# A two-layer perceiver step on eight cores: first queries as three single-pass products, first chunk read in slices, experts in halves, reciprocal of the distances by logarithm

## The edit

1. **Start.** The first context chunk comes in three column slices of 128 (three DMAs of SP, each with its own semaphore), and the three slices of Wk are issued from ACT's queue, each with its own semaphore. x, which stood third on SP's queue, is issued after context chunk 1. PE turns slice 0, then alternates: hi*hi products of slice d, turns of slice d+1, the other products of slice d. Fourteen warm-up products stand ahead of it instead of seven, and three more behind the first turns.
2. **Queries.** ACT and DVE split Wq (4 + 4 instructions of 128x512) and the turned XN; `queries` becomes 16 split products, 48 single-pass matmuls of 128 columns. DVE's norm(0), and PE's turn of XN, stand later: the norm behind the context split of chunk 1, the turn behind the values of chunk 0. ACT does its part of the splitting behind the values of chunk 0, DVE ahead of the key split of chunk 1.
3. **Distances.** a_inv = exp(-ln(denominator)) on ACT for both pairs instead of DVE's reciprocal; DVE multiplies and masks both pairs, POOL none. The activation table chosen after the scan holds ln as well as exp. Two warm-up products ahead of the turns instead of ten.
4. **Experts.** Hidden products, relu, turn, copy, value products, fold, sum and output DMA in two halves each (256 of the 512 columns, or two of the four slots), interleaved; the warm-up products between them are gone.

```diff
             for d in range(KC):
+                src = a["ctx_768"][0, 0:CH, tile_cols(d)].rearrange("(t p) d -> p t d", p=P)
+                sp.dma_start(ctx_in[0][:, :, tile_cols(d)], src).then_inc(ctx_first[d], 16)
+            wide(wkv_raw[:, 1, :, :], a["L0_xattn_Wv"], wv_in)
+            for g in range(1, NCH):
...
-                if g == 0:
-                    for d in range(KC):
-                        sp.dma_start(wkv_raw[:, 0, d, :], a["L0_xattn_Wk"][d * P:(d + 1) * P, :]).then_inc(wk_in, 16)
+                if g == 1:
                     sp.dma_start(X[:, :], a["x"][0]).then_inc(x_in, 16)
...
             for d in range(KC):
+                act.dma_start(wkv_raw[:, 0, d, :], a["L0_xattn_Wk"][d * P:(d + 1) * P, :]).then_inc(wk_in[d], 16)
...
-                    act.wait_ge(wv_in if i else wk_in, 16 if i else 16 * KC)
+                    act.wait_ge(wv_in if i else wk_in[d], 16)
...
+                if g == 0:
+                    act.wait_ge(wq_in, 16)
+                    for k in range(KD):
+                        copy(wq_hi[:, k, :], wq_x0[:, k, :]).then_inc(wq_hi_done, 1)
+                    act.wait_ge(xt_ps, 1)
+                    copy(xt_hi[:, :, :], by_tile(7, KD)).then_inc(xt_ready, 1)
...
+            act.wait_ge(a_ps, ADEN_PS)
+            for pair in PAIRS_OF_TILES:
+                link(act.activation(a_inv[:, pair, :], by_tile(2, KD)[:, pair, :], ACT.Ln))
+                act.activation(a_inv[:, pair, :], a_inv[:, pair, :], ACT.Exp, scale=-1.0).then_inc(ainv_done, 1)
...
                 take_keys_lo(g)
+                if g == 0:
+                    take_context_lo(1)
+                    dve.wait_ge(x_in, 16)
+                    norm(0, X[:, :])
+                    for k in range(KD):
+                        dve.wait_ge(wq_hi_done, k + 1)
+                        low(wq_lo[:, k, :], wq_x0[:, k, :], wq_hi[:, k, :]).then_inc(wq_lo_done, 1)
+                    dve.wait_ge(xt_ready, 1)
+                    low(xt_lo[:, :, :], by_tile(7, KD), xt_hi[:, :, :]).then_inc(xt_lo_done, 1)
...
-            for pair in PAIRS_OF_TILES:
-                dve.reciprocal(a_inv[:, pair, :], by_tile(2, KD)[:, pair, :]).then_inc(ainv_done, 1)
...
                 for m in range(KD):
-                    ins = full_mm(PS[:, 7, tile(m)], lambda k: wq_x0[:, k, tile(m)], lambda k: XT[:, k, :], KD)
+                    ins = split_mm(PS[:, 7, tile(m)], lambda k: wq_hi[:, k, tile(m)], lambda k: wq_lo[:, k, tile(m)],
+                                   lambda k: xt_hi[:, k, :], lambda k: xt_lo[:, k, :], KD)
...
+                    turn_first(0)
+                    stay_warm(3, 7)
+                    for d in range(KC - 1):
+                        pe.wait_ge(cthi_done, d + 1)
+                        pe.wait_ge(w_hi, d + 1)
+                        for m in range(KD):
+                            mm(PS[:, 3 + m, :], wkv_hi[:, 0, d, tile(m)], ct_hi[:, d, cols], d == 0, False)
+                        turn_first(d + 1)
+                        pe.wait_ge(ctlo_done, d + 1)
...
-            stay_warm(7, 4)
-            turn_chunk(0)
+            stay_warm(14, 4)
...
-            stay_warm(10, 1)
+            stay_warm(2, 1)
...
+            expert_hidden(0, 5, range(KD)).then_inc(e_ps, 1)
+            expert_hidden(1, 2, range(KD - 1))
+            turn_hidden(0, 6)
+            expert_hidden(1, 2, range(KD - 1, KD)).then_inc(e_ps, 1)
             pe.wait_ge(eval_in, 16 * GROUPS)
+            pe.wait_ge(e_act, EHT0_DONE)
+            expert_values(0, 7, range(2))
+            turn_hidden(1, 1)
+            expert_values(1, 4, range(2))
+            pe.wait_ge(e_act, EHT1_DONE)
+            expert_values(0, 7, range(2, EPT)).then_inc(e_ps, 1)
+            expert_values(1, 4, range(2, EPT)).then_inc(e_ps, 1)
+            for half, bank in ((0, 0), (1, 3)):
+                pe.wait_ge(e_dve, EY0_DONE + half)
+                mm(PS[0:OWN, bank, 0:D // 2], fold[:, :], e_y[:, HALVES[half]], True, True).then_inc(e_ps, 1)
```

More of the change, by code:

```diff
@@ L95, in perceiver_program @@
         XN = keep("XN", [P, D])
+        xt_at = cursor[0]
         XT = keep("XT", [P, KD, P])
@@ L292, in time_blocks, with tile_cols @@
             return t[:, :].rearrange("p (g k t) -> p g k t", g=GF, t=BLK)
+        def tile_cols(d):
+            return slice(d * P, (d + 1) * P)
         def every_other(t, rows, i):
@@ L461, in _ @@
                 sp.dma_start(e_val[g][:, :, :], values[:, EPT * g:EPT * (g + 1), :]).then_inc(eval_in, 16)
-            sp.wait_ge(x_done, 6)
-            sp.dma_start(out, x_own[:, :]).then_inc(out_done, 16)
-            sp.wait_ge(out_done, 16)
+            for i, half in enumerate(HALVES):
+                sp.wait_ge(x_done, 6 + i)
+                sp.dma_start(out[:, half], x_own[:, half]).then_inc(out_done, 16)
+            sp.wait_ge(out_done, 32)
         @block.gpsimd
@@ L527, in _ @@
             pool.tensor_tensor(X[:, :], X[:, :], bias_out[:, :], ALU.add).then_inc(bias_added, 1)
[L529 to L534, removed]
             inverse_root(5, OWN)
-            pool.wait_ge(x_done, 6)
+            pool.wait_ge(x_done, 7)
         @block.scalar
@@ L607, in _ @@
             for d in range(KC):
+                act.dma_start(wkv_raw[:, 0, d, :], a["L0_xattn_Wk"][d * P:(d + 1) * P, :]).then_inc(wk_in[d], 16)
+            for d in range(KC):
                 take_context_hi(0, (d,))
@@ L1642, in _, with group_mm @@
             pe.wait_ge(e_act, ESELT_DONE)
-            def group_mm(bank, width, lhsT, rhs, slices):
-                for k in range(slices):
+            def group_mm(bank, width, lhsT, rhs, steps, slices):
+                for k in steps:
                     for g in range(GROUPS):
@@ L1649, in group_mm @@
                 return ins
-            group_mm(6, EPT, lambda g, k: e_xt[:, k, :], lambda g, k: e_selt[:, k, tile(g, EPT)], KD).then_inc(e_ps, 1)
-            pe.wait_ge(ekey_in, 16 * KD)
-            group_mm(5, D, lambda g, k: e_xt[:, k, :], lambda g, k: e_key[:, k, tile(g, EPT), :], KD).then_inc(e_ps, 1)
-            stay_warm(3, 7)
-            pe.wait_ge(e_dve, EH_DONE)
-            for i in range(EPT):
-                ins = turn(PS[:, 6, tile(i)], e_h[:, i, :])
-            ins.then_inc(e_ps, 1)
@@ L1659, in _, with expert_hidden @@
-            stay_warm(3, 5)
-            pe.wait_ge(e_act, EHT_DONE)
-            pe.wait_ge(eval_in, 16 * GROUPS)
-            group_mm(7, D, lambda g, i: e_ht[:, i, tile(g, OWN)], lambda g, i: e_val[g][:, i, :], EPT).then_inc(e_ps, 1)
-            stay_warm(4, 5)
-            pe.wait_ge(e_dve, EY_DONE)
-            mm(PS[0:OWN, 0, :], fold[:, :], e_y[:, :], True, True).then_inc(e_ps, 1)
+            def expert_hidden(i, bank, steps):
+                return group_mm(bank, D // 2, lambda g, k: e_xt[:, k, :],
+                                lambda g, k: e_key[:, k, EPT * g + 2 * i:EPT * g + 2 * i + 2, :], steps, KD)
@@ new lines, in turn_hidden, with expert_values @@
+            def turn_hidden(i, bank):
+                pe.wait_ge(e_dve, EH0_DONE + i)
+                for slot in range(2):
+                    ins = turn(PS[:, bank, tile(slot)], e_h[:, 2 * i + slot, :])
+                ins.then_inc(e_ps, 1)
+            def expert_values(half, bank, steps):
+                return group_mm(bank, D // 2, lambda g, i: e_ht[:, i, tile(g, OWN)],
+                                lambda g, i: e_val[g][:, i, HALVES[half]], steps, EPT)
+            group_mm(6, EPT, lambda g, k: e_xt[:, k, :], lambda g, k: e_selt[:, k, tile(g, EPT)], range(KD), KD
+                     ).then_inc(e_ps, 1)
```

106 lines of the change are left out of this document (60 added, 46 removed).

## The program it belongs to

```
x = x + xattn0(layernorm(x), ctx)        # queries x@Wq, keys ctx@Wk, values ctx@Wv, 8 heads of 64, 2048 keys of 384
x = x + gated_scan(layernorm(x))
x = x + chosen_half_attention(layernorm(x))
x = x + xattn1(layernorm(x), ctx, ctx)
q, k, v = split(layernorm(x) @ w_qkv + b_qkv)                    # 16 heads of 32, causal
dot = q @ k.T
scores = dot*dot / (|q|^2 + |k|^2 - 2*dot + 1e-6) + mask
x = x + (softmax(scores) @ v) @ w_out + b_out
sel = sigmoid(xn @ expert_sel.T)                                 # 16 experts of 128
x = x + sum_e sel_e * relu(xn @ keys_e) @ values_e               # xn = layernorm(x)
```

## The kernel as it stood

| what | value |
|---|---|
| time, median of 3 runs | 281.35 us (281.11 to 284.87) |
| profiled execution, its own time | 281.41 us |
| span of its slowest core (core 5) | 279.3 us; the eight cores 276.2 to 279.3 |
| outside of the span | 281.41 - 279.3 = 2.1 us |
| PE busy | 265.8 us of 279.3, 95% |
| DVE, ACT, POOL busy | 46%, 40%, 10% |
| granted TensorE clock, mean of core 5 | 0.993 of 2.4 GHz |

### Profiler output for the unedited kernel

One profiled execution on the slowest core, in us unless ns is written; L12 is line 12 of the kernel. 1 busy time (PEld: TensorE's weight loads), 2 busy tenths in 40 slices (PEclk: granted clock), 3 DMA queues, 4 the chain that ended last, 5 costly groups with the idle time before them and its releaser, 6 DMA issues.

```text
span 279.3 us, 4096 instructions; the slowest of 8 cores (276.2 to 279.3 us)
## 1 busy us (share of the span) xinstructions
PE 265.8 (95%) x1659; PEld 199.7 (72%) x1659; DVE 129.4 (46%) x244; ACT 112.2 (40%) x236; POOL 28.2 (10%) x37
## 2 busy tenths in 40 slices
PE   5799999999999997979989999999999999999995
PEld 4678889888887886868567484546588886848642
DVE  0648254554275776566132953425123533365301
ACT  1529366265445677576125359402032410212000
POOL 1051000000000000000020000495001002020000
PEclk9999999999999999999999999999999999999988
DMA  6997200000004002974899910900069999995000
GB/s 194 288 196 165 70 0 4 1 0 0 2 0 134 16 2 67 260 270 113 261 259 274 308 39 4 239 23 0 0 140 301 139 287 285 251 327 195 2 0 9
DMA packets 22529, 35.81 MB, mean 128 GB/s; under 512 B 3632, under 2 KB 8768, under 8 KB 22512
## 3 DMA queue, kind: packets, MB, share of 16 engines
q1 hardware_dynamic: 22512, 35.57, 46.0%
HBM read 35.50 MB, written 0.07 MB: 127 GB/s over the span
## 4 chain that ended last, share of the span: by engine, by line
PE 84%; DVE 7%; ACT 3%; DMA 3%; issue 1%; SPq 0%; POOL 0%; DVEq 0%; ACTq 0%
PE PS L1129 74%; PE PS L1154 7%; DVE negmax L828 3%; PE PS L1647 3%; DMA wkv_raw<-in_L_xattn_Wk 3%; ACT probs L591 1%; DVE probs_t L838 1%; ACT L672 0%; DVE ot_x L854 0%; SPq L403 0%; ACT c_p L720 0%; DVE bn L784 0%; DVE c_max L1027 0%; DVE wkv_lo L796 0%; DVE c_pt_lo L796 0%
## 5 line engine op out<-in xcount | busy, mean ns | idle before, releaser
L796 DVE TENSOR_TENSOR kst<-PS,kst 64x512 fp32r<-64x512 f32 x32 | 22.1, 689 | 29.1 <-ACT kst L549 28.5
L549 ACT ACTIVATE kst<-PS 64x512 fp32r<-64x512 f32 x32 | 19.0, 594 | 17.7 <-PE PS L1129 17.2
L1129 PEld LDWEIGHTS PS<-ident 128*128 128x128 f32 x146 | 19.7, 208 | 7.9 <-issue 6.0
L479 POOL TENSOR_TENSOR rstd<-var_eps,nhalf 128x1 f32<-128x1 f32 (+1 forms) x6 | 3.3, 550 | 206.3 <-DVE var_eps L786 206.3
L1129 PE MATMUL PS<-ident 128*128 128x128 f32 x146 | 22.3, 299 | 1.6 <-POOL ident L482 1.6
L591 ACT ACTIVATE probs<-PS,negmax 128x512 f32<-128x512 f32 x32 | 21.6, 687 | 4.5 <-DVE negmax L831 4.5
L1129 PE MATMUL PS<-ct_hi,wkv_hi 128*128 128x512 f32 x48 | 20.0, 417 | 1.6 <-DVE wkv_lo L796 1.6
L828 DVE TENSOR_REDUCE negmax<-PS 128x1 f32<-128x1024 f32 x16 | 19.4, 1220 | 2.1 <-PE PS L1129 2.0
L1129 PE MATMUL PS<-ct_hi,wkv_lo 128*128 128x512 f32 x48 | 19.9, 414 | 0.0
L1129 PE MATMUL PS<-ct_lo,wkv_hi 128*128 128x512 f32 x48 | 19.7, 410 | 0.0
L1129 PE MATMUL PS<-wkv_hi,ct_hi 128*128 128x512 f32 x48 | 19.1, 397 | 0.0
(11 more groups left out here) (309 smaller groups left out, 485.7 us busy)
## 6 DMA issues: line engine op xcount, KB each, us to landing
e_val<-in_L_ffn_values SPq DMA_DIRECT2D x4, 1024.0 KB, 12.1
ctx_in<-in_ctx SPq DMA_DIRECT2D x4, 768.0 KB, 6.0
cx<-in_ctx SPq DMA_DIRECT2D x1, 3072.0 KB, 18.4
wq_x<-in_L_xattn_Wq SPq DMA_DIRECT2D x1, 1024.0 KB, 13.8
wo_x<-in_L_xattn_Wo SPq DMA_DIRECT2D x1, 1024.0 KB, 7.3
gwv<-in_L_attn_Wv SPq DMA_DIRECT2D x1, 1024.0 KB, 7.3
gwg<-in_L_attn_Wg SPq DMA_DIRECT2D x1, 1024.0 KB, 14.0
gwo<-in_L_attn_Wo SPq DMA_DIRECT2D x1, 1024.0 KB, 15.9
```

The costliest lines, as they stand in the source:

```text
L479: pool.tensor_tensor(rstd[0:rows, :], var_eps[0:rows, :], nhalf[0:rows, :], ALU.pow).then_inc(norm_rstd, 1)
L549: return act.activation(out_ap, in_ap, ACT.Copy, scale=scale)
L796: return dve.tensor_tensor(out_ap, full, high.bitcast(F32), ALU.subtract)
L1129: return pe.matmul(bank_ap, lhsT, rhs, start=first, stop=last)
```

## A guess before measuring

PE was taken to bound the kernel (84% of the span), with distances bound by DVE's reciprocals and experts by a chain across engines. -4.0 + 1.7 - 1.7 - 3.4 = -7.4 from 281.4 gave 274.0; own range 272 to 276, 8-in-10 range 271.8 to 280.0.

## On the chip

| | before | after |
|---|---|---|
| median of all runs beside each other (10 each) | 281.43 us (280.88 to 285.64) | 274.87 us (274.67 to 276.80) |
| profiled execution, its own time | 281.41 us | 275.13 us |
| span of core 5, the slowest in both | 279.3 us | 273.4 us |
| the eight spans | 276.2 to 279.3 us | 271.7 to 273.4 us |

What follows compares the result with a forecast made beforehand.

Steps and rivals of the forecast that it cites:

- The start: From PE's beginning to the end of chunk 0's keys: slices let products begin at about 9.1 and end at 18.3, not 22.31; -4.0.
- lies beside the products: At the start, per slice: PE has 3.1 us of work, ACT 1.2 and DVE 1.4, so DVE's work was costed as hidden.
- Rival (c): At the start: slices land together or the clock rises late, so the gain is only 1.0; time 277.0, chance 0.12.
- The queries: 48 single-pass products of 128 columns, priced like a turn at 0.11 each: 5.3 us instead of 3.57, +1.7.
- (a): Queries: short products don't run single-pass and take 0.223 each, 10.7 for 48; time 279.4, chance 0.28.
- (b): Queries: the load of weights hides, so products take 0.068 each; time 272.0, chance 0.07.
- What was costed at nothing around it: Around the queries: XN at 27.9, as PE asks for it; splits of Wq and XN ready before PE wants them at 36.5.
- The distances: Reciprocal's start to second pair's maximum: ACT's ln and exp replace DVE's reciprocal, maximum 1.7 earlier; -1.7.
- The experts: First hidden product to output DMA: interleaved halves end at 273.85 against 277.26, -3.4; -4.3 at the full clock.
- Rival (d): Ahead of the turns of a_p: without warm-up products the clock falls to 1.2 GHz, costing 9.8; time 283.8, chance 0.04.

## Afterwards

### Why the prediction was right, and where it was wrong

**The start (-4.0 forecast, -3.2 on core 5): mis-sized.** Place and cause held: first product at 9.37 (9.1 forecast), no row of it 0.44 apart. But 36 products and eight turns were costed at 9.2 with nothing between them; they took 19.11 - 9.37 = 9.74. The third slice's wait for DVE's `wkv_lo` is 0.25 of it (the row at 16.27), the turns are 0.72 instead of 1.0, and the products the other 8.77 instead of 8.2: next to turns they stand up to 0.27 apart. That DVE's part "lies beside the products" failed in the third slice. Rival (c), a gain of only 1.0, is refuted by the start alone: keys at 18.15 to 19.37, where they ended at 20.46 to 22.58. The size on core 5 also hangs on where before's profiled execution put that core, 22.31; the mean over the cores gained 3.0 (21.57 to 18.61).

One reading under it was loose. The prediction called the products 0.44 apart in the earlier trace rows a low granted clock. The busy times by stretch of before, core 5, have 1.00 in the clock's column in that stretch as in a later one:

```profile
12.00:15.00 3.00, 3.00 (x8) 2.32 (x8) 2.34 (x6) 1.95 (x4) 0.44 (x1) 1.00 1.02 345
18.00:21.00 3.00, 3.00 (x15) 2.48 (x14) 0.00 (x0) 0.54 (x1) 1.02 (x6) 1.00 0.88 73
```

At the start the half rate shows in the pitch alone (8 products in 3 us against 15 records later), and that it was the granted clock is not shown.

**The queries (+1.7, measured +1.74): right**, and the two rivals on them are refuted: 0.111, neither 0.223 (a) nor 0.068 (b). The Trainium skill (TensorE: Matmul & The Clock Gate, Back-to-back issue gap) with its some 81 ns is not borne out for these four-byte operands: 0.110 to 0.111 at 64 and 128 columns. The nearest row, a turn, was the right price. A row that tells the load from the columns stood in the trace of before as well, and would have spoken against (b): the 32 records of `probs_t` with `vx`, 64 columns of weights, from 97.31 to 99.21, 0.059 each.

**What was costed at nothing around it held**: XN is done at 28.43 and PE takes it at 28.62 without idle time; ACT's and DVE's splits end at 31.98 and 33.09, some 0.4 and 0.7 later than forecast, and PE wants them at 37.25.

**What was not in the sum: +1.04 between the queries and the choice of rows.** The prediction put this stretch at nothing and asked nothing of the transfers in it. It is tempting to say that an earlier PE overtook cw_q, but the rows don't have it so. SP issues cw_q behind an event of PE (`xo_ps`), 98.7 behind the end of the queries in both kernels (141.2 on core 5 after, 142.7 before), so the transfer moved forward with PE. PE asks for it 119.9 behind the end of the queries, so a transfer of more than 21.2 is waited for. It took 17.6 to 22.4 over the cores before and 16.2 to 22.4 after, and two cores of eight waited each time. That one of them was core 5, the core of the sum, is chance. Core 5 loses 1.24 ahead of cw_q's first turn (121.12 against 119.88 on a core that does not wait) and takes 0.58 of it back behind (71.72 against 72.30), so 0.66. The other 0.37 is a later hand-over from PE to DVE that all kernels with split queries share. Rows of the changed kernel, then of the version with full queries and cw_q first, on core 4:

```profile
165.52 0.65 PE L1182 MATMUL PS<-ident,ggate 128*128 128x128 f32 x4
166.65 0.69 DVE L991 TENSOR_TENSOR gyt<-PS,got 128x512 f32<-128x512 f32 x1 [1.19 <-PE PS L1182]
167.40 3.70 PE L1157 MATMUL PS<-gwo,gyt 128*128 128x512 f32 x8 [0.36 <-DVE gyt L991]
```

```profile
164.02 0.66 PE L1173 MATMUL PS<-ident,ggate 128*128 128x128 f32 x4 [0.15 <-DVE ggate L977]
164.78 0.69 DVE L982 TENSOR_TENSOR gyt<-PS,got 128x512 f32<-128x512 f32 x1 [0.82 <-PE PS L1173]
165.53 3.70 PE L1148 MATMUL PS<-gwo,gyt 128*128 128x512 f32 x8
```

The same four turns are followed by DVE 1.13 after their start instead of 0.76. Cores that do not wait for cw_q take 72.3 from its turn to the choice of rows in every kernel with split queries, 71.95 in every one without, 120 us after the queries and with the same instructions there. (Those that wait, at the full clock, take 71.7 and 71.35.) Why stays open; it was not tried. It makes the split queries' price 1.74 + 0.37 = 2.1, near the 2.2 between the two medians.

**The distances (-1.7, measured -1.79): right.** The maximum of the second pair stands at 249.53, 3.03 behind the denominators (3.1 forecast).

**The experts (-3.4, measured -3.62): the number held, its make-up did not.** It set the new chain at the clock of 0.81 that the earlier trace rows show. Core 5 ran at 1.00 this time. For the full clock the prediction gave -4.3, which is 9.3 to the last output transfer's issue; DVE's last sum ended at 271.47, 9.9 behind 261.54. The 0.6 are mostly hand-overs: the first value product stands 4.16 behind the first hidden one (3.92 forecast), and a quarter of the value products with the two turns behind it takes 1.36 (265.70 to 267.06), where 0.85 and two turns of 0.12 were summed. At equal clock the part is worth 2.34, where the predicted 9.3 would have made it 12.65 - 0.35 - 9.3 = 3.0 (0.35 is the output's issue, which the 9.3 leaves out); that core 5 shows 3.62 is luck of the clock in the profiled run of before. Rival (d), a fall to 1.2 GHz where the warm-ups are gone, did not come: 1.00 to the end.

So the sign, each part's place and nearly the size were foreseen. The 1.5 us by which the span's gain (5.9) falls short of the sum (7.4) are the start (0.8) and the unforeseen stretch (1.04), less 0.3 in the other terms. Some of the agreement is luck: on core 5 the clock before was worth 1.28 to the change and the wait for cw_q cost it 0.66, and neither was in the sum. The mean of the spans gained 5.3; that the time gained 6.4 comes with the narrower spread of the cores, of which the prediction, made on one core, says nothing.

### What to carry to other kernels

Three single-pass products for one full product pay only where columns set the pitch: at 128 columns 48 loads of weights cost 5.3 us where 32 records of full products cost 3.57; at 512 columns three take 0.68, where a full product takes 0.88 (eight records of `aw_v` with XT from 246.29 to 249.82). Price an unseen short product by a turn, not by a line through long ones. Look for waits on transfers on all cores of the kernel before, not only on its slowest: the wait for cw_q stood there on two others, and another execution hands it to other cores. And compare spreads over the cores, since the slowest sets the time: slices at the start gained more there than on the mean core.

### What the runs showed of the chip that was not expected

- **Half rate while PE is busy.** With 64 query columns, core 1 goes from products 0.11 apart to 0.21 in the midst of the queries. Its busy times by stretch:

```profile
36.00:40.00 4.00, 4.00 (x35) 3.88 (x33) 2.75 (x4) 1.19 (x3) 0.00 (x0) 0.99 0.01 2
40.00:44.00 4.00, 4.00 (x20) 4.00 (x20) 0.00 (x0) 0.04 (x1) 0.00 (x0) 0.50 0.02 4
44.00:48.00 4.00, 4.00 (x19) 3.69 (x19) 1.50 (x3) 3.90 (x7) 0.00 (x0) 0.66 0.00 0
```

  PE has no idle time in any of them, and the granted clock stands at 0.50, which is 1.2 GHz. Four cores of eight did this in the queries, and two more (3 and 5) right behind them (0.69 and 0.75 from 44 to 48, PE busy throughout); with 128 and 256 columns none did in the queries. The cause stays open.
- **0.81 at the end comes and goes.** Before, cores 4 and 5 took 13.9 for the experts, the other six 12.65. In the version with cw_q first, cores 0 to 3 took 11.1 and cores 4 to 7 10.31; core 0's row:

```profile
262.00:269.00 7.00, 6.54 (x78) 2.72 (x70) 2.06 (x5) 0.68 (x2) 0.00 (x0) 0.84 0.00 0
```

  With 256 query columns it came on cores 2 and 3 alone. So it came with the warm-ups and no halves, and with the halves and no warm-ups, and stayed away from other cores of the same executions. What decides it was not settled.
- **A wait's price depends on the clock behind it.** A wait of 1.18 for cw_q left the clock at 1.00 and gave 0.58 back; one of 1.6 stood ahead of a stretch at 0.83 and cost its core 1.04 more behind it instead. The length alone does not decide: with the distances alone a wait of 1.25 (core 3) was followed by a clock of 0.50 and cost 1.06 more, with 64 query columns one of 1.95 (core 2) left the clock at 1.00.
